# Scores in quarters of the array, six stacking transfers a turn, and a new order of the engines' turns in a cross-attention and gated-FFN kernel

## Chip, cores and metric

One core of a Trainium2 chip. The metric is the device time in microseconds of one execution. Below, a *turn* is one pass of the hand-written software pipeline of the first part of the kernel.

## The reference

`x` is 128 sequences of 64 rows of 128 numbers, `ctx` the same shape. For each sequence:

```
q = LN(x) @ Wq.T + bq;  k = ctx @ Wk.T + bk;  v = ctx @ Wv.T + bv       # 16 heads of 8
x = x + softmax(q k^T / sqrt(8)) v @ Wo.T + bo
y = LN(x)
for side in (out, in):                       # "gated bottleneck"
    c = grouped_conv(y) -> 32 numbers a row;  c = batchnorm over all 8192 rows
    score[side] = softmax(gelu(c) @ lin.T + b) ;  keep the 32 largest of 128 a row
x = x + (y @ W) * score_out_kept + (y * score_in_kept) @ W + bias
```

The batch norm needs the mean and variance over all rows, so the kernel has two parts: attention and the convolution for all groups, then the gates.

## The kernel before

The 128 sequences are 16 groups of eight; a group is four pairs `p`, each with two halves `a`, so 512 rows. A turn `t` of `for t in range(FIRST, LAST + 1)` (t = -3 to 18) works on several groups at once: it loads and prepares group t+2 and t+3, takes row maxima of group t, does the softmax of group t-1, output and second norm of group t-2, and the convolution of group t-3. Each engine has its own loop over the turns with its steps in an order written out by hand; semaphores tie them.

Scores need more than bf16, so q and k are split in three bf16 parts each (by `split_keys`, `split_queries` on POOL, the first two groups' queries on DVE). `write_parts` (L260) writes the parts to a scratch in DRAM and `stack` (L275) reads them back so that the contraction dimension of one matmul holds (part, element of the head) pairs: RUNS = (3, 2, 1) runs of parts, 24, 16 and 8 rows, for both halves `a`, 96 rows in all. Queries (`qst`) have 16 heads x 256 rows in a line, 8 KB. Keys (`kst`) hold the two halves side by side, so each key line lands in pieces of 128 bytes; the rows of the other half are zero, which is what the memsets of `kst` at the start are for. Three such stacks rotate.

`query_side` (L364) makes scores with queries in the rows, 8 calls a turn, each 4 heads x 2 pairs = 8 matmuls that write the column halves of one bank; DVE takes row maxima (`row_max`, L784), which are split (`max_parts`), turned (`turn_max`, L375), copied by ACT (`max_out`) and sent by a DMA from ACT's queue (L609) into four more rows of `qst`, against rows of -1 in `kst`. `key_side` (L320), 4 calls of 16 matmuls of 100 x 128 weights, then makes scores minus maximum with keys in the rows, and ACT takes the exponential (`exp_half`, L568). `values` (L335) multiplies by the values, `turn_attn` (L344) and `out_proj` (L350) give the output, DVE adds (`residual`) and takes the second norm's statistics. `keys` (L384), `queries` (L390), `values_in` (L396) and `convolve` (L412) share the bank `ps_proj`; `turn_x` (L420), `turn_x2` (L405) and `turn_max` share `ps_turn`. POOL makes 1/sqrt(var) with two chains of four instructions a turn (`rstd`), one for each norm.

SP's turn, in order: load ctx of t+3 (L226) and x of t+5 (L222), stack keys then queries of t+1 (twelve issues), write the parts of t+2 (four issues). SP's queue takes one issue after the other.

PE's turn in the order of the trace: row, row, column, queries; x2 turned, attention turned, values; row, row, column, ... and so four times, one of the other steps in each quarter.

After the turns come the batch norm, the gelu (L689) and 16 rounds of gates in which DVE finds the 32 largest by `max` (L926) and `match_replace` (L935).

Of the kernel before, what the change touches and what calls it, by code (L numbers as in the profile page):

```python
# [7 lines left out]
F32 = mybir.dt.float32  # L8
# [15 lines left out]
RUNS = (3, 2, 1)  # L24
ROWS = sum(RUNS) * DH
STRIDE = 4
MROWS = 2 * ROWS
KROWS = MROWS + 4
# [10 lines left out]
STACK = 16 * 2 * len(RUNS)  # L39
WRITES = 16 * 2  # L40
RESTS = 10


def spread(a, n):

    start = {3: 0, 2: 1, 1: 1 + STRIDE * 2 * DH}[n] + 2 * a
    return slice(start, start + STRIDE * (n * DH - 1) + 1, STRIDE)

# [7 lines left out]
def build(nc, x, ctxT, wq, wk, wv, wo, bqk, bv, bo, bf, ffn_w, conv, gate_cols, lin_w, ident, minus_rows, ones_row, out):  # L56
    with ExitStack() as ctx:
# [14 lines left out]
        qst = [sb(f"qst{s}", [128, HEADS, HALF], BF16) for s in range(STACKS)]  # L72
        kst = [sb(f"kst{s}", [128, HEADS, PAIRS, 2, SEQ], BF16) for s in range(STACKS)]
        cT = [sb(f"cT{s}", [128, PAIRS, 2 * SEQ]) for s in range(CTX_RING)]
# [19 lines left out]
        ag1 = sb("ag1", [128, PAIRS, 2])  # L94
        ag2 = sb("ag2", [128, PAIRS, 2])
        ve1 = sb("ve1", [128, PAIRS])
        ve2 = sb("ve2", [128, PAIRS])
        rs1 = sb("rs1", [128, PAIRS])
        rs2 = sb("rs2", [128, TILES])
        nm1 = sb("nm1", [128, PAIRS])  # L100
        nm2 = sb("nm2", [128, TILES])
# [17 lines left out]
        gcol = sb("gcol", [2 * GATES, 3])  # L119
        half_neg = sb("half_neg", [128, PAIRS])  # L120
# [4 lines left out]
        for s in range(2):  # L125
            room = kst[s][:, :, :, :, :].bitcast(F32).rearrange("r h p a m -> r (h p a m)")
# [6 lines left out]
        q_scratch = [nc.dram_tensor(f"q_scratch{s}", (2, PARTS, 128, HALF), BF16).ap() for s in range(2)]  # L133
        k_scratch = [nc.dram_tensor(f"k_scratch{s}", (2, PARTS, 128, HALF), BF16).ap() for s in range(2)]
# [10 lines left out]
        ps_row = [ps(f"ps_row{i}", [128, 4, 2, SEQ]) for i in range(2)]  # L145
# [4 lines left out]
        ps_logits = [[b[:, :, :, :].rearrange("q h a t -> q (h a t)").rearrange("q (t c) -> q t c", t=2) for b in ps_row],  # L150
                     [b[:, :, :].rearrange("q h t -> q (h t)").rearrange("q (t c) -> q t c", t=2) for b in ps_col]]
# [4 lines left out]
        id_in, qk_in, rest_in, rows_in = sem("id_in"), sem("qk_in"), sem("rest_in"), sem("rows_in")  # L156
        x_in = [sem(f"x_in{s}") for s in range(4)]
        ctx_in = [sem(f"ctx_in{s}") for s in range(CTX_RING)]
        q_moved = [sem(f"q_moved{s}") for s in range(STACKS)]
        k_moved = [sem(f"k_moved{s}") for s in range(STACKS)]  # L160
# [18 lines left out]
        dve_half, dve_idb, dve_zero, dve_frame = sem("dve_half"), sem("dve_idb"), sem("dve_zero"), sem("dve_frame")  # L179
        dve_ab, dve_ve2, dve_nm2 = sem("dve_ab"), sem("dve_ve2"), sem("dve_nm2")  # L180

        gp_rs1, gp_rs2, gp_split, gp_xb, gp_bn = (sem(f"gp_{n}") for n in ("rs1", "rs2", "split", "xb", "bn"))
        gp_zero = sem("gp_zero")
# [33 lines left out]
        def _(sp):  # L217
# [6 lines left out]
            def load_ctx(g):  # L224
                wait(sp, pe_v, g - CTX_RING + 1)
                sp.dma_start(cT[g % CTX_RING][:, :, :], ctxT[:, g]).then_inc(ctx_in[g % CTX_RING], 16)  # L226
# [3 lines left out]
            for dst, src in ((wk_sb, wk), (bqk_sb, bqk), (wq_sb, wq)):  # L230
                sp.dma_start(dst[:, :], src).then_inc(qk_in, 16)
            sp.dma_start(idf[:, :], ident).then_inc(id_in, 16)
            load_x(1)
            load_ctx(1)
# [4 lines left out]
            for s in range(STACKS):  # L239

                if s == 1:
                    sp.wait_ge(gp_zero, 1)
                else:
                    sp.wait_ge(dve_zero, s // 2 + 1)
                if s == 2:
                    load_x(2)
# [884 lines left out]
```

## Time and profile before

| | |
|---|---|
| time, median of 2 runs | 552.2 us (550.72 to 553.69) |
| profiled execution, its own time | 557.29 us |
| its span | 555.5 us |
| busy PE, DVE, ACT, POOL | 413.5, 440.2, 375.7, 322.6 us |
| first query-side scores (turn 0) | 35.1 us |
| first gelu of the gates' part | 307.8 us |

The shares are over the whole span, in which two parts with different limits follow each other; a stretch has to be read by itself.

### The profile page before, as it was taken

The page shows a single profiled execution, that of the slowest core. Times are in us where ns is not written, and L with a number is a line of the kernel's source. Part 1 is how long each engine was busy: PE and PEld are TensorE (multiplying, and loading weights), DVE is VectorE, ACT ScalarE, POOL GpSimd, SP SyncE. Part 2 cuts the span into 40 slices and gives each one's busy share as a digit, 9 for nine tenths or more (in the row PEclk, how much of TensorE's full clock was granted, in tenths as well). Part 3 has the DMA queues.
Part 4 walks back from the last instruction along what each step waited for, and adds up shares of the span by engine and source line. Part 5 has one row for each costly group of instructions (what it writes and reads, how often), then busy time and mean ns, then how long its engine had stood idle before and what let it go on. Part 6 is the DMA issues. An engine that isn't in the chain of part 4 may idle for free.

```text
span 555.5 us, 15584 instructions
## 1 busy us (share of the span) xinstructions
PE 413.5 (74%) x5186; PEld 321.9 (58%) x5186; DVE 440.2 (79%) x2180; ACT 375.7 (68%) x1058; POOL 322.6 (58%) x390
## 2 busy tenths in 40 slices
PE   3466999999999899999994666666666666666642
PEld 1234877777777677778772445554455555554431
DVE  7643487777777667677453699999999999999997
ACT  3424488788887688877374997666766666666673
POOL 7456578777777677772110026665566666666662
PEclk9997699999999899999698555555555555555556
DMA  5888777888887887777000000000000000000001
GB/s 136 171 207 207 186 167 171 192 195 195 197 202 190 199 174 180 166 164 164 11 5 1 0 2 19 19 19 21 19 20 20 19 21 1 19 21 19 19 20 38
DMA packets 138679, 52.78 MB, mean 95 GB/s; under 512 B 105114, under 2 KB 130907, under 8 KB 137051
## 3 DMA queue, kind: packets, MB, share of 16 engines
q1 hardware_dynamic: 136424, 51.27, 38.2%
q8 instruction: 41, 0.67, 0.5%
q10 hardware_dynamic: 2176, 0.52, 0.5%
q14 instruction: 38, 0.31, 0.2%
HBM read 34.47 MB, written 16.78 MB: 92 GB/s over the span
## 4 chain that ended last, share of the span: by engine, by line
DVE 42%; SPq 22%; PE 15%; DMA 9%; ACT 6%; issue 4%; POOL 2%; DVEq 0%; ACTq 0%; POOLq 0%
DVE kst L935 22%; SPq L275 20%; DVE top_next L926 12%; DVE top_first L926 5%; PE ps_pv L335 4%; DMA k_scratch<-k_parts 4%; DMA qst<-q_scratch 3%; PE ps_col L320 3%; DMA qst<-mT 2%; PE ps_row L364 2%; ACT gates L689 2%; SPq L260 1%; PE ps_mix L350 1%; ACT x2n L573 1%; PE ps_proj L390 1%
## 5 line engine op out<-in xcount | busy, mean ns | idle before, releaser
L784 DVE TENSOR_REDUCE m<-ps_row 128x8 f32<-128x512 f32 x128 | 82.4, 686 | 59.9 <-PE ps_row L364 59.8
L935 DVE MATCH_REPLACE8 kst<-top_next,kst 128x128 f32<-128x128 f32 x384 | 110.3, 474 | 0.0
L568 ACT ACTIVATE pT<-ps_col 128x512 f32<-128x512 f32 x128 | 68.7, 589 | 33.4 <-PE ps_col L320 33.4
L926 DVE MAX8 top_next<-kst 128x8 f32<-128x128 f32 x384 | 87.3, 470 | 0.0
L935 DVE MATCH_VALUE_LOAD kst<-top_next,kst 128x8 f32 x384 | 84.7, 278 | 0.0
L335 PE MATMUL ps_pv<-vx,pT 128*64 128x18 f32 x2048 | 74.8, 215 | 0.0
L335 PEld LDWEIGHTS ps_pv<-vx,pT 128*64 128x64 f32 x2048 | 68.4, 143 | 7.3 <-issue 5.8
L525 PE MATMUL ps_proj<-wf_sb,x2T 128*128 128x128 f32 x128 | 33.2, 441 | 45.3 <-ACT x2T L722 45.3
L573 ACT ACTIVATE x2n<-xr,nm,rs 128x128 f32<-128x128 f32 x128 | 52.6, 490 | 10.9 <-POOL nm L984 9.0
L525 PEld LDWEIGHTS ps_proj<-wf_sb,x2T 128*128 128x128 f32 x128 | 28.5, 327 | 51.7 <-ACT x2T L722 51.7
L364 PE MATMUL ps_row<-kst,qst 96*64 96x128 bf16 x1024 | 43.4, 230 | 11.3 <-DMA qst<-q_scratch 11.2
L1050 POOL TENSOR_SCALAR neg_max<-top_first 128x4 f32<-128x4 f32 x32 | 7.1, 223 | 73.7 <-DVE top_first L926 73.7
L320 PEld LDWEIGHTS ps_col<-qst,kst 100*128 100x128 bf16 x1024 | 35.5, 101 | 22.7 <-issue 12.4
L320 PE MATMUL ps_col<-qst,kst 100*128 100x64 bf16 x1024 | 43.3, 198 | 5.8 <-DMA qst<-mT 5.8
L702 ACT ACTIVATE kst<-kst,neg_max 128x128 f32<-128x128 f32 x128 | 39.1, 392 | 5.7 <-DVE kst L935 5.7
L364 PEld LDWEIGHTS ps_row<-kst,qst 96*64 96x64 bf16 x1024 | 33.9, 117 | 15.5 <-DMA qst<-q_scratch 13.8
L745 ACT ACTIVATE k<-ps_mix,rsum 128x128 f32<-128x128 f32 x60 | 17.2, 369 | 32.5 <-PE ps_mix L541 32.5
L541 PE MATMUL ps_mix<-wf_sb,q 128*128 128x128 f32 x120 | 31.1, 441 | 10.3 <-ACT q L741 10.3
L1060 POOL TENSOR_TENSOR kst<-kst 128x1024 f32<-128x1024 f32 x15 | 35.4, 2357 | 2.8 <-ACT kst L702 2.7
L541 PEld LDWEIGHTS ps_mix<-wf_sb,q 128*128 128x128 f32 x120 | 26.7, 327 | 16.3 <-ACT q L741 16.3
L980 POOL TENSOR_TENSOR rs<-ve,half_neg 128x4 f32<-128x4 f32 x31 | 32.2, 1038 | 4.5
L536 PE MATMUL ps_pv<-idf,kst 128*128 128x128 f32 x60 | 16.3, 427 | 24.0 <-POOL kst L1064 24.0
(125 smaller groups left out, 1099.1 us busy)
## 6 DMA issues: line engine op xcount, KB each, us to landing
k_scratch<-k_parts SPq DMA_DIRECT2D x32, 192.0 KB, 2.9
q_scratch<-q_parts SPq DMA_DIRECT2D x32, 192.0 KB, 3.1
kst<-k_scratch SPq DMA_DIRECT2D x32, 192.0 KB
qst<-q_scratch SPq DMA_DIRECT2D x32, 192.0 KB
xr<-in_x_dram SPq DMA_DIRECT2D x16, 256.0 KB, 4.3
cT<-in_ctxT_dram SPq DMA_DIRECT2D x16, 256.0 KB, 3.5
kst<-k_scratch SPq DMA_DIRECT2D x32, 128.0 KB
qst<-q_scratch SPq DMA_DIRECT2D x32, 128.0 KB
```

The source lines that it names most:

```text
L275: sp.dma_start(dst, src).then_inc(moved[d], 16)
L320: mm = pe.matmul(ps_col[pp][:, hh, :], k_cols(s, KROWS, h, p), qst[s][0:KROWS, h, p * SEQ:(p + 1) * SEQ], start=True, stop=True)
L335: mm = pe.matmul(pv_flat[pp * SEQ:(pp + 1) * SEQ, h * 2 * VW:(h + 1) * 2 * VW], pT[:, 2 * j + pp, hh, :], vx[s][:, 2 * hp + pp, h, :], sta ...
L364: mm = pe.matmul(ps_row[b % 2][pp * SEQ:(pp + 1) * SEQ, hh, :, :], qst[s][0:MROWS, h, p * SEQ:(p + 1) * SEQ], k_cols(s, MROWS, h, p), star ...
L525: mm = pe.matmul(ps_proj[:, p * DIM:(p + 1) * DIM], x2T[:, p * 128:(p + 1) * 128], wf_sb[:, :], start=True, stop=True)
L541: mm = pe.matmul(ps_mix[:, p * DIM:(p + 1) * DIM], xsT[:, p * 128:(p + 1) * 128], wf_sb[:, :], start=True, stop=True)
L568: act.activation(pT[:, b % PT_RING, :, :], ps_col[b % 2][:, :, :], ACT.Exp, scale=SCALE).then_inc(act_exp, 1)
L573: ins = act.activation(dst[:, p, :], xr[:, PAIRS * g + p, :], ACT.Identity, bias=nm[:, n:n + 1], scale=rs[:, n:n + 1])
L702: return act.activation(part, part, ACT.Exp, bias=neg_max[s][:, n:n + 1])
L784: dve.tensor_reduce(m32[:, b // 4, :, 4 * j:4 * j + 4].rearrange("q a h -> q h a"), ps_row[b % 2][:, :, :, :], AX.X, ALU.max).then_inc(dve ...
L926: ins = dve.max(top[:, n, :], src)
L935: ins = dve.match_replace(picked[s][:, p, cols], top[:, n, :], src, PICKED)
```

## The change

- **Stacks.** One tensor `stacks[s]` holds queries and keys side by side, `[128, 2, 16, 256]`. Half `a` takes the rows 64a to 64a+49: three runs of two parts each, `RUNS = ((MID, MID), (HIGH, MID), (MID, HIGH))`, 48 rows, and two rows of maxima against -1. Each `stack` transfer fills 16 rows of both at once; six a turn instead of twelve. No zero rows are needed, so the memsets go.
- **Scores.** Each head and pair is made for each half by itself: weights of 48 (50) rows x 64 columns, 64 moving columns, on one quarter of the array; four in a row on four quarters. 128 matmuls for each side and turn instead of 64. `ps_row[a]` and `ps_col[a]` are the halves' banks, so a call takes both banks and waits for both.
- **Maxima** go out from SP (`maxima`), two transfers of 2 rows for each half of the pairs: the second half of group t-1 ahead of the stacking, the first half of group t ahead of the writes. ACT issues none.
- **Convolution** in two matmuls of 256 columns, on two column halves; ACT adds the bias in two steps; `gcol` is doubled.
- **Roots.** One chain on POOL for both norms (first norm of t+4 with second norm of t-2).
- **Start.** The first keys are split on DVE; wk, bqk, wq are loaded from ACT's queue; the first norm's root has the short path that the last one has.
- **Order** of all engines' turns; `bank_free` works out which use of a shared bank comes before.

```diff
-RUNS = (3, 2, 1)
+RUNS = ((MID, MID), (HIGH, MID), (MID, HIGH))
-        qst = [sb(f"qst{s}", [128, HEADS, HALF], BF16) for s in range(STACKS)]
-        kst = [sb(f"kst{s}", [128, HEADS, PAIRS, 2, SEQ], BF16) for s in range(STACKS)]
+        stacks = [sb(f"stacks{s}", [128, 2, HEADS, HALF], BF16) for s in range(STACKS)]
...
-            def stack(g, scratch, done, moved, to_keys):
+            def stack(g, a):
                 s, d = g % 2, slot(g)
+                wait(sp, k_out[s], WRITES * (g // 2 + 1))
+                wait(sp, q_out[s], WRITES * (g // 2 + 1))
+                wait(sp, pe_col, 8 * (g - STACKS + 1))
+                for run, (q_first, k_first) in enumerate(RUNS):
+                    step = PARTS + k_first - q_first
+                    src = scratch[s][a, q_first:q_first + 2 * step].rearrange("(k n) (i h) t -> k n i h t", k=2, h=HEADS)[:, 0:2]
+                    rows = slice(a * 64 + run, a * 64 + run + len(RUNS) * (2 * DH - 1) + 1, len(RUNS))
+                    sp.dma_start(stacks[d][rows, :, :, :].rearrange("r k h t -> r k (h t)"),
+                                 src.rearrange("k n i h t -> (n i) k (h t)")).then_inc(moved[d], 16)
+
+            def maxima(g, hp):
+                wait(sp, act_mT, 2 * g + hp + 1)
+                wait(sp, pe_col, 8 * (g - STACKS + 1))
                 for a in range(2):
+                    rows = slice(a * 64 + ROWS, a * 64 + KROWS)
+                    sp.dma_start(qst[slot(g)][rows, :, hp * 128:(hp + 1) * 128],
+                                 mT[a * 2 * HEADS:(a + 1) * 2 * HEADS, hp, :]).then_inc(m_moved[hp][slot(g)], 16)
 
             for t in range(FIRST, LAST + 1):
-                if 2 <= t + 3 < GROUPS:
+                if 3 <= t + 3 < GROUPS:
                     load_ctx(t + 3)
                 if 3 <= t + 5 < GROUPS:
                     load_x(t + 5)
+                if there(t - 1):
+                    maxima(t - 1, 1)
                 if there(t + 1):
-                    wait(sp, act_mT, 2 * t)
-                    wait(sp, pe_col, 8 * (t - 1))
-                    stack(t + 1, k_scratch, k_out, k_moved, True)
-                    stack(t + 1, q_scratch, q_out, q_moved, False)
+                    stack(t + 1, 0)
+                    stack(t + 1, 1)
+                if there(t):
+                    maxima(t, 0)
                 if there(t + 2):
...
+            def query_side(g, hp, j):
+                s = slot(g)
+                if hp == 0 and j == 0:
+                    wait(pe, moved[s], STACK * uses(g))
+                wait(pe, dve_max, 8 * g + 4 * hp + 2 * j)
+                for hh in range(HEADS // 2):
+                    h = j * (HEADS // 2) + hh
+                    for pp, a in ((0, 0), (1, 1), (1, 0), (0, 1)):
+                        rows = slice(a * 64, a * 64 + ROWS)
+                        cols = slice((2 * hp + pp) * SEQ, (2 * hp + pp + 1) * SEQ)
+                        mm = pe.matmul(ps_row[a][pp * SEQ:(pp + 1) * SEQ, hh, :], qst[s][rows, h, cols], kst[s][rows, h, cols],
+                                       start=True, stop=True)
+                        if hh == HEADS // 2 - 1 and pp != a:
+                            mm.then_inc(pe_row, 1)
...
-                pe.matmul(ps_proj[0:2 * GATES, :], conv_sb[:, :], x2T[:, :], start=True, stop=True).then_inc(pe_conv, 1)
+                for half in range(2):
+                    mm = pe.matmul(ps_proj[half * 64:half * 64 + 2 * GATES, 0:HALF], conv_sb[:, :],
+                                   x2T[:, half * HALF:(half + 1) * HALF], start=True, stop=True)
+                mm.then_inc(pe_conv, 1)
```

`key_side` has the same form as `query_side`, with `kst` as weights, 50 rows and `ps_col`, and waits for `act_exp` 8g + 4hp + 2j. PE's new turn is: values(t-2,1,1), key(t-1,0,0), query(t,0,0); turn_max(t-1,1), queries(t+2), out_proj(t-2,0); key(t-1,0,1), query(t,0,1); turn_x2(t-3), turn_attn(t-2,1), values_in(t), out_proj(t-2,1), turn_max(t,0); query(t,1,0), key(t-1,1,0); values(t-1,0,0), values(t-1,0,1), convolve(t-3); query(t,1,1), key(t-1,1,1); turn_x(t+3), keys(t+3), turn_attn(t-1,0), values(t-1,1,0).

## Rows read from the trace of the kernel before

**Rows 1.** Stretches: us, then busy us of each engine, clock, DMA share, GB/s

```profile
35.10:68.70 33.60, 28.45 (x380) 21.71 (x381) 15.56 (x44) 16.10 (x33) 20.15 (x27) 0.75 0.83 204
68.70:265.60 196.90, 185.93 (x3784) 149.14 (x3782) 144.71 (x459) 153.02 (x336) 140.39 (x201) 0.99 0.78 181
265.60:307.80 42.20, 32.04 (x496) 24.46 (x496) 18.85 (x64) 21.73 (x45) 4.98 (x10) 0.79 0.01 3
...
400.00:500.00 100.00, 64.17 (x217) 51.52 (x218) 100.00 (x665) 68.57 (x260) 62.83 (x56) 0.50 0.05 17
```

**Rows 2.** The page's chain that ended last, by line

```profile
DVE kst L935 22%; SPq L275 20%; DVE top_next L926 12%; DVE top_first L926 5%; PE ps_pv L335 4%; DMA k_scratch<-k_parts 4%; DMA qst<-q_scratch 3%; PE ps_col L320 3%; DMA qst<-mT 2%; PE ps_row L364 2%; ACT gates L689 2%; SPq L260 1%; PE ps_mix L350 1%; ACT x2n L573 1%; PE ps_proj L390 1%
```

**Rows 3.** SP's queue in a turn, then single pieces of the chain

```profile
99.82 6.77 SPq L275 DMA_DIRECT2D kst<-k_scratch  x6
106.64 3.95 SPq L275 DMA_DIRECT2D qst<-q_scratch  x6
...
114.67 6.70 SPq L275 DMA_DIRECT2D kst<-k_scratch  x6
...
109.97 3.37 DMA qst<-q_scratch
...
115.50 2.22 SPq L275
...
124.33 1.01 SPq L275
```

**Rows 4.** DMA packets of the page

```profile
DMA packets 138679, 52.78 MB, mean 95 GB/s; under 512 B 105114, under 2 KB 130907, under 8 KB 137051
```

**Rows 5.** PE in one turn: start, us, instruction, count, idle before

```profile
113.39 0.41 PE L364 MATMUL ps_row<-kst,qst 96*64 96x128 bf16 x8 [0.60 <-DMA qst<-q_scratch]
...
113.39 0.64 PE L364 MATMUL ps_row<-kst,qst 96*64 96x128 bf16 x16 [0.60 <-DMA qst<-q_scratch]
113.95 0.64 PE L320 MATMUL ps_col<-qst,kst 100*128 100x64 bf16 x16
114.43 1.10 PE L390 MATMUL ps_proj<-xnT,wq_sb 128*128 128x512 f32 x2
...
121.11 1.04 PE L412 MATMUL ps_proj<-x2T,conv_sb 128*64 128x512 f32 x2
122.08 0.64 PE L320 MATMUL ps_col<-qst,kst 100*128 100x64 bf16 x16
...
126.81 1.13 PE L335 MATMUL ps_pv<-vx,pT 128*64 128x18 f32 x32
128.70 0.64 PE L364 MATMUL ps_row<-kst,qst 96*64 96x128 bf16 x16 [0.76 <-DMA qst<-q_scratch]
```

**Rows 6.** ACT's issue of the maxima

```profile
113.47 0.56 ACTq L609 DMA_DIRECT2D qst<-mT  x1
```

**Rows 7.** The start: DVE, ACT, SP and PE

```profile
1.71 3.47 DVE L839 MEMSET kst<- 128x4096 f32 x1 [0.82 <-issue]
...
16.49 0.43 DVE L817 CAST q_parts<-q 128x512 bf16<-128x512 f32 x1
...
18.86 0.89 SPq L260 DMA_DIRECT2D q_scratch<-q_parts  x2
...
22.55 5.88 SPq L275 DMA_DIRECT2D kst<-k_scratch  x6
28.47 3.94 SPq L275 DMA_DIRECT2D qst<-q_scratch  x6
...
35.07 1.06 PE L364 MATMUL ps_row<-kst,qst 96*64 96x128 bf16 x16 [2.88 <-DMA qst<-q_scratch]
```

**Rows 8.** The first gelu, on ACT

```profile
307.83 0.81 ACT L689 ACTIVATE gates<-gates,gate_ab 64x512 f32<-64x512 f32 x1 [1.27 <-DVE gate_ab L904]
```

**Rows 9.** Transfers of the maxima in the chain: start, us

```profile
76.18 3.37 DMA qst<-mT
...
166.94 4.41 DMA qst<-mT
```

More of the change, by code:

```diff
@@ L304, in _, with bank_free @@
         def _(pe):
-            def k_cols(s, rows, h, p):
-                return kst[s][0:rows, h, p, :, :].rearrange("r a m -> r (a m)")
+            IN_TURN = ((act_mT, -1, 2, 2), (act_x2T, -3, 1, 1), (act_mT, 0, 1, 2), (act_xT, 3, 1, 1))
+            IN_PROJ = ((act_q, 2, 1, 1), (act_v, 0, 1, 1), (act_conv, -3, 1, 1), (act_k, 3, 1, 1))
+            IN_MIX = ((dve_x1, -2, 1, 2), (act_attnT, -2, 2, 2), (dve_x1, -2, 2, 2), (act_attnT, -1, 1, 2))
+            def bank_free(users, me, g):
+                t = g - users[me][1]
+                for back in range(me - 1, me - 1 - 8 * len(users), -1):
+                    left, d, first, each = users[back % len(users)]
+                    before = t + back // len(users) + d
+                    if there(before):
+                        pe.wait_ge(left, first + each * before)
+                        return
             def key_side(g, hp, j):
@@ new lines, in ff_rows_out, with gates_out @@
+            def ff_rows_out(g):
+                wait(act, pe_x2T, g + 1)
+                wait(act, pe_conv, g)
+                act.activation(x2T[:, :], ps_turn[:, :], ACT.Copy).then_inc(act_x2T, 1)
+            def gates_out(g):
+                if g == 0:
+                    act.wait_ge(rest_in, 16 * RESTS)
+                wait(act, pe_conv, g + 1)
+                for half in range(2):
+                    rows = slice(half * 64, half * 64 + 2 * GATES)
+                    g0 = g * GTOK + half * HALF
+                    ins = act.activation(gates[0:2 * GATES, g0:g0 + HALF], ps_proj[rows, 0:HALF], ACT.Identity, bias=gcol[rows, 0:1])
+                ins.then_inc(act_conv, 1)
@@ L651, in _ @@
                     max_out(t, 0)
-                if f:
-                    if t == 3:
-                        act.wait_ge(rest_in, 16 * RESTS)
-                    wait(act, pe_conv, t - 2)
-                    g0 = (t - 3) * GTOK
-                    act.activation(gates[0:2 * GATES, g0:g0 + GTOK], ps_proj[0:2 * GATES, :], ACT.Identity,
-                                   bias=gcol[:, 0:1]).then_inc(act_conv, 1)
-                if d:
+                if there(t - 3):
+                    gates_out(t - 3)
@@ L1019, in _ @@
             pool.wait_ge(dve_half, 1)
[L1020 to L1025 removed]
+            for t in range(FIRST - 1, LAST + 1):
+                if there(t):
+                    add_bias(t)
+                if t > FIRST + 1 and there(t + 2):
                     split_keys(t + 2)
```

553 lines of the change are left out of this document (257 added, 296 removed).

## Prediction

> **What bounds the kernel now.** I first read the stretches [rows 1]. From 307.8 us on the kernel works on the gates: DVE is busy 100.00 us of 100, its top-k rounds are the largest entry of the chain that ended last [rows 2], and the change leaves that part alone. What can move lies before it: 35.1 us up to the first query-side scores, turns 0 and 1 (33.6 us), thirteen turns in 196.9 us, 15.15 us each, and a tail of 42.2 us.
>
> In the thirteen turns no engine is full by its busy share except PE (185.93 of 196.90 us), while the chain names SP's queue at L275 [rows 2]. So I read the two side by side. SP issues without a pause [rows 3]: keys' stacking 6.77 us, queries' 3.95 us, writes and loads the rest, and the next turn's stacking begins at 114.67, 14.85 us after the last one. Single key-stacking issues take up to 2.22 us where the six query ones take 0.66 each, at most 1.01; each key row lands in 64 pieces of 128 bytes, 98,304 of the 105,114 packets under 512 B by count of the program [rows 4]. The last query transfer takes 3.37 us and PE starts the next turn when it has landed. PE, for its part, works from 113.39 to 127.94 us almost without a gap, 14.5 us, and then waits 0.76 us for that transfer [rows 5]. The reader is to see two near-equal bounds: SP with its transfers near 15, and PE at 14.5 right behind. Freeing SP alone is worth 0.6 us a turn.
>
> **The change part by part.** Everything is summed against the profiled execution, 557.3 us (span 555.5 and 1.8 around it), 5.1 us above the median of 552.2.
>
> *Stacking.* Twelve issues (6.77 + 3.95 us) become six of 16 rows by two long pieces of 8 KB. At a query issue's 0.66 us six take 4.0, at its worst 6.1 us; I take 4.2. The bytes stay. Four issues of maxima come to SP, two a turn for each half, 0.6 us each (ACT's issue of one takes 0.56 [rows 6]): +2.4 us. Writes and loads stay near 4.0 us (110.6 to 114.67). SP has then 4.2 + 2.4 + 4.0 = 10.6 us a turn and isn't the bound. ACT loses two issues of 0.56 us plus their gaps, and gains some 0.3 us for the gate bias in two halves (an estimate); it was busy 153.02/13 = 11.8 us a turn beside the issues, so it ends near 12.1. The maxima's two waits in SP now stand ahead of the stacking and of the writes: stacking of group t+1 waits for turn t's second maximum, at 2 to 2.5 us of the turn, then is issued by 8 and lands by 11, before 14. The writes wait for the first half's maximum at 9, land by 15.5, and are wanted at about 17. Both have cover.
>
> *Scores in quarters.* Two calls of L364 (16 matmuls of 128 columns) take 0.56 us start to start, one call of L320 (16 of 64 columns) 0.48 us [rows 5]; four of each are 4.16 us a turn. After, there are eight calls of 32 matmuls with 64 columns: per head four, one on each quarter. Call the time of four T; the turn spends 64 T. No row shows a quarter at work. Bounds from the nearest rows: the pair of L364 matmuls on two column halves takes 0.56/8 = 70 ns with the change of form in it, and (0.64 - 0.41)/4 = 57 without; L320's take 0.48/16 = 30 ns each, one behind the other. If four quarters overlap as fully as two halves seem to, T lies between 28 (half of the 57, for half the columns) and 60 ns; if every matmul costs 28 ns in turn, T is 112. A call of L320 lasts 0.64 us both behind L364 and behind the 0.97 us of the convolution [rows 5], in which its instructions could all be fetched ahead; that speaks for a limit in the array, not in issuing, and quarters take such a limit away. I take T = 55, close to the 57 of the nearest row with tiles side by side: 3.5 us.
>
> For the other end, the Trainium skill, TensorEngine Tiling, Instruction Overhead, says that a matmul with one free column takes as long as one with sixty, and TensorE: Matmul & The Clock Gate ("Wait — 56ns, not 53.3ns?") puts the least distance between starts at about 25 ns however small the matmul is. Read as a limit of the whole engine this speaks against the change; it would make an estimate of T = 100 ns. The same page (The mechanism, in Part 3) has tiles of different rows starting about 4 ns apart, which would let T be that of one tile. No row here decides between them.
>
> *Convolution in halves.* L412 takes 0.97 us (121.11 to 122.08). Two halves on two column halves with 256 columns each: 0.5 us if side by side, 1.0 if not. I take 0.5, a gain of 0.5, because L364's pairs do run so.
>
> *Turn order.* PE's other work stays. For changes of form and waits I add 0.6 us: forms change about as often as now, at 0.1 us each, but two calls wait for both banks at once. PE's turn is then 14.5 - 4.16 - 0.5 + 0.6 + 64 T = 10.4 + 64 T = **14.0 us** at T = 55 ns. DVE (144.71/13 = 11.1 us) and POOL (140.39/13 = 10.8) keep clear of it; one chain of roots instead of two takes work off POOL, which nobody waits for long: 0. Thirteen turns give 13 x (14.0 - 15.15) = **-15 us**; bounds of T = 40 and 70 ns: -27 and -2.
>
> *Start.* The three memsets of the stacks go, one of which holds DVE from 1.71 to 5.18 and others until the query split begins at 16.49 [rows 7]. The first queries leave ACT about 2 us earlier by my estimate, near 12.9, since the statistics behind the first memset come about 1 us earlier and the root is handed over directly. The split on DVE takes 2.4 us as before (16.49 to 18.86), the keys' 2.4 us go ahead of it while DVE would wait; done near 15.4, so the writes of the queries go at 15.5 instead of 18.86; landing 3.4 us, stacking from 19 to 23.2, landed by 26, where now its two parts start at 22.55 and 28.47 and PE begins at 35.07. That is **-9 us** (-5 to -11).
>
> *Turns 0 and 1*, 33.6 us now, wait for SP too: stacking of group 1 then starts at about 26.5, is landed at 34, and turn 2 begins near 53 instead of 68.7. Beyond the 9 above **-7 us** (-2 to -9).
>
> *Tail.* It is a row of hand-overs between PE, ACT and DVE, without transfers; fewer scores' microseconds: **-1 us** (0 to -3). The gelu at 307.83 [rows 8] moves by the whole sum.
>
> Sum: -15 - 9 - 7 - 1 = **-32 us**, profiled 525, median **520 us**. With the bounds of this case alone: 510 to 538.
>
> **The rivals.** *Small matmuls go one behind the other* (T = 112 ns). The turn is 10.4 + 7.2 = 17.6 us: 13 x 2.45 = +32, tail +3, start -9: +26 us, **578 us**, slower. It decides from T near 80 ns on, where the turn is 15.6 and the start's gain is used up. For it: all paces in these rows are 28 to 30 ns per matmul, whatever the form. Against it: the pace doesn't change when PE had time to fetch ahead. This is what the skill's 25 ns rule would do here; the price is from the rows.
>
> *A wait takes the place of SP's bound.* The second half's maxima leave SP at about 3.7 us of the turn, and PE wants them at about 7. They landed 3.37 and 4.41 us after the issue began, with ACT's queue to themselves [rows 9]; at 4.4, with stacking of 1.5 MB close behind them, PE waits 1.1 us a turn and the turn is 15.1 as before: only start and turns 0 and 1 are gained, -16 us, **536 us**. For it: the 4.41 us [rows 9] and a DMA share of 0.78 [rows 1]. Against: the long pieces need less of the DMA engines, and the wait is shorter than the slack at the lower landing time.
>
> *Quarters are faster than taken* (T = 30). PE needs 12.3 us, ACT with 12.1 comes beside it, and the turn is 12.9: 13 x -2.25 - 16 - 3 = -48 us, **504 us**.
>
> **How the numbers follow.** The forecast has 0.50, small matmuls in a row 0.20, the new wait 0.15, fast quarters 0.15. Two per cent, about what a measurement of this kernel can tell from no change, is 541 and 563 us. Faster: 0.50 + 0.15, and 0.09 of the new wait: 0.74. Slower: 0.17 of the 0.20, the rest being T between 80 and 90: 0.17. Within: 0.09. The range 502 to 560 takes in the forecast, the new wait, fast quarters but for their end, and leaves out most of the slow case.
>
> **What the profile after would show.** Right: SP with idle time ahead of its waits for the maxima; six L275-like issues of 0.6 to 0.8 us; the first scores at about 26 us; a call of 32 quarter matmuls in 0.44 us; turns of 14.0 us with PE over 95% busy; the gelu at about 276; DVE's part unchanged. Wrong: such a call taking 0.8 us or more (first rival), PE idle ahead of the key side of the second half behind the maxima's transfer (second), or calls of 0.25 us and ACT without gaps (third). If the first scores don't start before 31 us the start was mis-sized.

## The result, and the profile after

| | before | after |
|---|---|---|
| time, median | 552.73 us of 10 runs (547.02 to 556.31) | 650.64 us of 11 runs (643.01 to 660.19) |
| ratio | | 1.173, 95% interval 1.167 to 1.180: slower |
| profiled execution, its span | 557.3, 555.5 us | 663.5, 661.4 us |
| up to the first scores | 35.1 us | 33.6 us |
| turns 0 and 1 | 33.6 us | 40.7 us |
| thirteen turns | 196.9 us | 295.1 us |
| tail to the first gelu | 42.2 us | 43.4 us |
| gates' part | 247.7 us | 248.6 us |

The forecast was 520 us, 502 to 560. The differences (-1.5, +7.1, +98.2, +1.2, +0.9) add up to the 105.9 us between the spans; nearly all of it is in the thirteen turns, 22.7 us each instead of 15.15. The profiled execution of after is one of its slower runs, so that the profiles lie 8 us further apart than the medians.

The first view is the stretches, as in [rows 1]: us, then busy us of PE, PEld, DVE, ACT, POOL, then clock, DMA share and GB/s.

```profile
33.60:74.30 40.70, 27.24 (x581) 19.53 (x585) 16.66 (x44) 14.55 (x30) 23.15 (x30) 0.73 0.81 166
74.30:369.40 295.10, 224.14 (x5482) 179.13 (x5474) 149.77 (x457) 160.14 (x348) 126.38 (x158) 0.70 0.65 121
369.40:412.80 43.40, 32.11 (x705) 25.81 (x693) 19.99 (x68) 24.26 (x52) 4.97 (x10) 0.66 0.02 4
500.00:600.00 100.00, 64.56 (x219) 51.49 (x218) 100.00 (x666) 70.16 (x265) 60.93 (x55) 0.50 0.05 19
```

No engine is full in the second line. PE has 71 us without work (11 before), and its work has grown to 224.14 us from 185.93 at a granted clock of 0.70 instead of 0.99. Then the page: chain by engine and by line, which answers to [rows 2], instruction fetches (q8), landing times, and the packets, which answer to [rows 4].

```profile
PE 40%; DVE 36%; issue 14%; ACT 5%; DMA 4%; SPq 1%; POOL 0%; ACTq 0%; DVEq 0%; POOLq 0%
DVE stacks L977 18%; PE ps_pv L356 12%; DVE top_next L968 10%; PE ps_col L339 4%; PE ps_proj L406 4%; PE ps_row L385 4%; DVE top_first L968 4%; PE ps_proj L400 3%; PE ps_mix L370 3%; PE ps_turn L440 2%; PE ps_proj L415 2%; ACT gates L711 2%
...
q8 instruction: 58, 0.95, 0.7%
...
stacks<-scratch SPq DMA_DIRECT2D x96, 256.0 KB, 7.8
scratch<-k_parts SPq DMA_DIRECT2D x32, 192.0 KB, 5.0
...
DMA packets 41223, 52.95 MB, mean 80 GB/s; under 512 B 6106, under 2 KB 31899, under 8 KB 38043
```

SP has left the chain (L275 and L260, 21% in [rows 2]; 1% now), and in its place stands "issue": time in which an engine waited for nothing that the profile shows. The small packets are gone as planned, yet a transfer takes 7.8 us to land. Where "issue" lies one sees on PE's timeline (start, us, instruction, count, idle before), beside SP's queue in the same turn, which answers to [rows 5] and [rows 3]:

```profile
125.81 0.45 PE L385 MATMUL ps_row<-stacks 48*64 48x64 bf16 x32
126.09 0.46 PE L339 MATMUL ps_col<-stacks 50*64 50x64 bf16 x32
126.48 2.05 PE L356 MATMUL ps_pv<-vx,pT 128*64 128x18 f32 x64
128.37 0.63 PE L432 MATMUL ps_proj<-x2T,conv_sb 128*64 128x256 f32 x4
128.93 0.44 PE L385 MATMUL ps_row<-stacks 48*64 48x64 bf16 x32
135.56 0.65 PE L339 MATMUL ps_col<-stacks 50*64 50x64 bf16 x32 [6.19 <-issue]
...
200.23 0.38 PE L385 MATMUL ps_row<-stacks 48*64 48x64 bf16 x24
207.18 0.32 PE L385 MATMUL ps_row<-stacks 48*64 48x64 bf16 x8 [6.57 <-issue]
```

```profile
119.25 1.29 SPq L276 DMA_DIRECT2D stacks<-mT  x2
120.65 4.17 SPq L268 DMA_DIRECT2D stacks<-scratch  x6
128.96 1.35 SPq L276 DMA_DIRECT2D stacks<-mT  x2
130.43 0.94 SPq L254 DMA_DIRECT2D scratch<-k_parts  x2
131.48 1.01 SPq L254 DMA_DIRECT2D scratch<-q_parts  x2
```

SP behaves as forecast, with idle time. PE stops for 6 us, once even between the 24th and the 25th matmul of one call, where no semaphore stands. I counted PE's instructions in the trace, weight loads, matmuls and waits: from 60 to 370 us every idle time of PE of over 1 us falls on a distance of a whole multiple of 256 instructions from the last one (14 among the 53 such block ends up to the first gelu, 74 us in all). PE's 58 fetches of 0.95 MB are 16,384 bytes each, which fits its 14,865 recorded instructions (2 x 7266 and 333 others) in blocks of 256. The fetch of the next block begins about when PE enters the present one, or later; over the first part at most 0.1 us before (1.4 us at most in any kernel below):

```
PE enters block   fetch of the next begins   lasts   PE enters next block   idle ahead of it
   119.77                120.94              0.98        126.11                 none
   126.11                132.47              1.68        135.56                 6.19
   149.09                158.09              1.55        160.86                 8.02
lag from entry to fetch, whole first part: before median 0.7, at most 2.3 us; after 1.6, at most 9.0 us
```

At 126.11 us the fetch waits 6.4 us, until the stacking transfers issued from 120.65 on have all but drained (their last packet ends at 133.1). The Trainium skill, Runtime: NRT & Kernel Launch, Instruction fetch mechanics, describes these blocks of 16 KiB and calls their cost "mostly hidden"; in the trace of before that holds, in this one it doesn't.

The packets of 8 KB, of which the stacking consists, have a median of 913 ns, against 388 before; the six transfers of a turn take 11.4 us from first to last packet (the median over the turns; 10.8 to 12.4). The rows that they replace stood otherwise: the old kernel spread them four partitions apart (its `STRIDE = 4`), and its six transfers of queries drained in 4.5 to 5.2 us with half the bytes. The new rows are three apart. The start shows the same, in the chain, which with SP's row answers to [rows 7]; the gelu of [rows 8] has moved to 412.8 us:

```profile
13.99 0.70 ACT q L597
...
19.94 0.71 SPq L268
...
23.24 10.21 DMA stacks<-scratch
33.45 0.14 issue
33.59 0.64 PE ps_row L385 x25
```

### The profile page after: what moved, and what is told of

Read it like the earlier page. It is cut to its first block, busy times and chain, and to the rows that moved or that the text cites. A ratio compares the mean times of both kernels' runs of the same rounds, so it can differ in the third digit from the quotient of the medians.

```text
span 661.4 us, 19633 instructions
## 1 busy us (share of the span) xinstructions
PE 450.2 (68%) x7266; PEld 351.3 (53%) x7266; DVE 441.2 (67%) x2184; ACT 383.6 (58%) x1074; POOL 305.0 (46%) x342
## 4 chain that ended last, share of the span: by engine, by line
PE 40%; DVE 36%; issue 14%; ACT 5%; DMA 4%; SPq 1%; POOL 0%; ACTq 0%; DVEq 0%; POOLq 0%
DVE stacks L977 18%; PE ps_pv L356 12%; DVE top_next L968 10%; PE ps_col L339 4%; PE ps_proj L406 4%; PE ps_row L385 4%; DVE top_first L968 4%; PE ps_proj L400 3%; PE ps_mix L370 3%; PE ps_turn L440 2%; PE ps_proj L415 2%; ACT gates L711 2%; DMA stacks<-scratch 2%; PE ps_proj L432 1%; PE ps_mix L364 1%
## 5 line engine op out<-in xcount | busy, mean ns | idle before, releaser
L977 DVE MATCH_REPLACE8 stacks<-top_next,stacks 128x128 f32<-128x128 f32 x384 | 111.0, 489 | 0.0
L968 DVE MAX8 top_next<-stacks 128x8 f32<-128x128 f32 x384 | 87.9, 484 | 0.0
L977 DVE MATCH_VALUE_LOAD stacks<-top_next,stacks 128x8 f32 x384 | 86.3, 293 | 0.0
L385 PE MATMUL ps_row<-stacks 48*64 48x64 bf16 x2048 | 35.9, 217 | 31.2 <-issue 25.6
L339 PE MATMUL ps_col<-stacks 50*64 50x64 bf16 x2048 | 36.2, 219 | 23.8 <-issue 19.1
L339 PEld LDWEIGHTS ps_col<-stacks 50*64 50x64 bf16 x2048 | 29.0, 131 | 38.3 <-issue 30.8
L385 PEld LDWEIGHTS ps_row<-stacks 48*64 48x64 bf16 x2048 | 28.6, 131 | 34.9 <-issue 30.3
L724 ACT ACTIVATE stacks<-stacks,neg_max 128x128 f32<-128x128 f32 x128 | 39.1, 392 | 5.8 <-DVE stacks L977 5.8
L400 PE MATMUL ps_proj<-cT,wk_sb 128*128 128x512 f32 x32 | 29.5, 1024 | 10.8 <-DMA wq_sb<-in_wq_dram 5.6
L1098 POOL TENSOR_TENSOR stacks<-stacks 128x1024 f32<-128x1024 f32 x15 | 35.3, 2355 | 2.8 <-ACT stacks L724 2.7
```

Of the source, the lines that this page charges most:

```text
L339: mm = pe.matmul(ps_col[a][pp * SEQ:(pp + 1) * SEQ, hh, :], kst[s][rows, h, cols], qst[s][rows, h, cols], start=True, stop=True)
L385: mm = pe.matmul(ps_row[a][pp * SEQ:(pp + 1) * SEQ, hh, :], qst[s][rows, h, cols], kst[s][rows, h, cols], start=True, stop=True)
L400: pe.matmul(ps_proj[:, :], wk_sb[:, :], cT[g % CTX_RING][:, :, :, :].rearrange("c a p m -> c (a p m)"), start=True, stop=True).then_inc(pe ...
L724: return act.activation(part, part, ACT.Exp, bias=neg_max[s][:, n:n + 1])
L968: ins = dve.max(top[:, n, :], src)
L977: ins = dve.match_replace(picked[s][:, p, cols], top[:, n, :], src, PICKED)
```

## The experiments

The queue of the fetches, the stops in it and the packets' durations are read from the trace record by record, alike for each kernel.

Two questions follow: why do the packets take more than twice as long, and is the late fetch their doing, or that of PE's denser program? The traces have 855 instructions of PE a turn instead of 595; the expectations below say 906 and 650, both too many, but the difference is right. A ratio is to the time of before in the same group of runs: 548.94 us for two queues, rows over all partitions, one head and eight rows, 548.98 for rows four apart, for before with its matmuls halved, for two under way and for both, 556.60 for the two with three under way, 557.56 for neighbouring rows, 552.73 for after. These differ by up to 9 us, so smaller differences between groups say nothing. In the table "turn" is the mean of the thirteen; "stops" counts those of over 1 us at block ends, from 40 us to the first gelu, and has the sum of all of over 0.5 us beside it; "lag" is that of the fetches.

```
kernel                      time    ratio  turn   8 KB    stops     lag, median  first
                            us             us     ns      (sum us)  and longest  scores
before                      552.7   1.000  15.14   388     0          0.7  2.3    35.1
after                       650.6   1.173  22.70   913    14 (75)     1.6  9.0    33.6
two queues                  636.4   1.155  21.4    761    12 (43)     1.8  8.7    32.7
rows over all partitions    595.9   1.081  18.2    626    15 (35)     1.6  5.2    31.2
one head stacked            551.2   1.004  14.26   898     2 (9)      1.3  6.1    33.1
eight rows a transfer       597.5   1.084  17.8    441     4 (10)     1.4  5.0    35.3
rows four apart             581.6   1.059  17.36   611    12 (31)     1.8  4.8    32.7
before, matmuls halved      559.3   1.016  15.83   407     0          0.7  2.2    34.8
two under way               600.1   1.090  18.42   587     5 (11)     1.3  4.1    35.3
four apart and two          573.8   1.042  16.24   418     3 (7)      1.3  3.4    34.6
four apart and three        566.6   1.019  16.06   538    10 (20)     1.6  4.8    33.4
three, maxima between       597.8   1.079  18.65   608     2 (8)      1.6  5.3    33.3
neighbouring rows           692.7   1.244  24.36  1078    15 (114)    1.5 10.6    36.0
```

**Two queues.** Half 1's stacking is issued by ACT.

```diff
-                    stack(t + 1, 1)                # SP
+                    stack(t + 1, 1)                # ACT, ahead of queries_out
```

> The transfers of half a=1 are issued from ACT's queue, at the same point of the turn, so that both halves of the partitions are filled at once. Theory A (each stacking transfer writes one half of the partitions and so runs at half rate, 912 ns median for a piece of 8 KB against 391 before; the backlog of 10 us delays the fetch of PE's instructions, and PE stands 5 to 8 us every third or fourth block of 256 instructions): pieces back near 450 ns, backlog 5 to 6 us, stalls of 2 us or less, about 570 us. Theory B (906 instructions of PE a turn instead of 650 are more than the fetch can bring, whatever the transfers do): about 650 us as the changed kernel. If two queues are served one after the other, 650 as well, with pieces at 900 ns.

636.36 us, 1.155 (1.137 to 1.173) of 548.94, far from the 570 of theory A. A second queue makes the packets 17% shorter in the median, but the six transfers still take 10.7 us from first to last packet instead of 11.4; the stops fall by 32 us. The queue's order has a share, but isn't what makes a transfer slow.

**Rows over all partitions.** A transfer's 16 rows stand eight apart, over both halves.

```diff
-                    rows = slice(a * 64 + run, a * 64 + run + len(RUNS) * (2 * DH - 1) + 1, len(RUNS))
+                    first = 2 + 3 * a + run
+                    rows = slice(first, first + 8 * (2 * DH - 1) + 1, 8)
```

> The same six transfers in the same order from the same source, but their 16 rows lie 8 partitions apart over all 128 instead of 3 apart within one half; the contraction then mixes rows, so the scores are not the reference's. The three memsets of the stacks come back (the unused rows must be zero), worth some 8 us at the start. Theory A: pieces at 390 to 450 ns, six transfers drained in 5 to 6 us, the wait of a block of PE's instructions 5 us at most and the stalls 2 us or less, turns near 15 us, 550 to 575 us. Theory B: stalls and time as in the changed kernel, 650 to 660 us.

595.91 us, 1.081 (1.060 to 1.103). The bytes, the pieces and the issues are as they were; the places in SBUF changed, and with them the memsets of the stacks came back, which can only cost time. Some 50 us came back (an estimate from the ratios). The cause of the slow packets is in the rows' places. The time is above the 550 to 575 of theory A: stops of 35 us are left.

**One head stacked.** From the third group on a transfer brings one head of sixteen.

```diff
+                    heads = slice(0, HEADS if g < STACKS else 1)
-                    sp.dma_start(stacks[d][rows, :, :, :].rearrange("r k h t -> r k (h t)"),
+                    sp.dma_start(stacks[d][rows, :, heads, :].rearrange("r k h t -> r k (h t)"),
...
```

> From group 3 on the stacking transfers bring one head of 16 (a sixteenth of the bytes, the other heads keep an older group's rows, so the scores are not the reference's); issues, semaphores and PE's instructions stay. Theory A: no PE stall over 1 us at a block's end, turns of 13 to 14.5 us set by PE or ACT, 515 to 535 us. Theory B: stalls stay, over 630 us. It also gives PE's own turn: by the forecast 14.0 us.

551.16 us, 1.004 (0.998 to 1.011). The stretch of thirteen turns and one turn of PE:

```profile
71.70:257.10 185.40, 176.11 (x5492) 143.43 (x5481) 152.05 (x457) 157.78 (x347) 127.51 (x160) 0.96 0.32 90
```

```profile
157.57 0.45 PE L340 MATMUL ps_col<-stacks 50*64 50x64 bf16 x32
157.90 0.45 PE L386 MATMUL ps_row<-stacks 48*64 48x64 bf16 x32
158.28 0.24 PE L395 MATMUL ps_turn<-idb,m_parts 128*64 128x128 bf16 x1
...
167.02 0.68 PE L433 MATMUL ps_proj<-x2T,conv_sb 128*64 128x256 f32 x4
167.63 0.45 PE L386 MATMUL ps_row<-stacks 48*64 48x64 bf16 x32
...
172.05 0.45 PE L340 MATMUL ps_col<-stacks 50*64 50x64 bf16 x32
```

This is the changed kernel with nearly no stacking traffic: 14.26 us a turn where the forecast had 14.0. The pair of calls takes 0.33 + 0.38 = 0.71 us start to start; in the trace of after, one call follows the other in 0.28 us (125.81 and 126.09): T = 35 ns for four quarters, 44 with the changes of form. Against it the kernel after loses 109.7 us in the same stretch: 61.7 in idle time (71.0 against 9.3), and 48.0 in which PE is busy for longer with the same matmuls, at a clock of 0.70 instead of 0.96. The kernel as a whole is no faster than before. Its start still holds the slow transfers (first scores at 33.1, turns 0 and 1 38.6 us, and the longest lag and the longer stop of the table's row); what the new form would win with these gone too, no run shows.

**Eight rows a transfer.** Twelve transfers of half the size.

```diff
-                                 src.rearrange("k n i h t -> (n i) k (h t)")).then_inc(moved[d], 16)
+                    for n in range(2):             # rows of part n only
+                        sp.dma_start(..., src[:, n].rearrange("k i h t -> i k (h t)")).then_inc(moved[d], 16)
```

> Each stacking transfer is split in two of 8 rows, twelve a turn. The Trainium skill (DMA: Bandwidth & Descriptors, on why a DMA increments its semaphore by 16) has 8 rows on 8 of the 16 DMA engines. Theory A: eight engines move everything, 8 ports at one engine each, so pieces take 450 ns but there are twice as many on an engine: the drain stays near 10 us; if the instruction fetch rides on one of the eight engines that are now free of stacking, the stalls go nonetheless and the time falls to 560 to 590 us; if it rides on one of the loaded ones, 650 us or more. Theory B: 650 us.

597.54 us, 1.084 (1.074 to 1.095), a little above the 560 to 590 of the better case. The packets are down to 441 ns and the stops to 10 us, though the twelve transfers take 11.4 to 13.5 us from first to last packet, no less than the six of after. So it isn't the length of the drain alone that delays a fetch. Whether it is that SP's twelve issues take 8.44 us and less stands in the queue at once, or that eight of the DMA engines are free of stacking, as the expectation has it, this run can't tell. Now SP is full, and PE waits for the maxima that stand behind twelve issues, a wait at the place where the forecast's second rival had one; SP's queue, and the waits of 120 to 300 us (total, times, longest):

```profile
196.00 1.28 SPq L278 DMA_DIRECT2D stacks<-mT  x2
197.40 8.44 SPq L270 DMA_DIRECT2D stacks<-scratch  x12
205.94 1.32 SPq L278 DMA_DIRECT2D stacks<-mT  x2
```

```profile
PEld ps_col L341 <- DMA stacks<-mT: 12.9, 6, 3.8
```

**Rows four apart.** Each half keeps its partitions; the 16 rows are four apart instead of three, the maxima stand in rows 3 and 7, the matmuls go over 64 rows, and the memsets of the stacks are back.

```diff
-                    rows = slice(a * 64 + run, a * 64 + run + len(RUNS) * (2 * DH - 1) + 1, len(RUNS))
+                    rows = slice(a * 64 + run, a * 64 + run + 4 * (2 * DH - 1) + 1, 4)
```

> The kernel after, with the 16 rows of each stacking transfer four apart instead of three (rows 64a+run+4i), the maxima in the rows 3 and 7 of each half, and all matmuls of the scores over 64 rows, with memsets of the stacks for the unused rows. The query side so also subtracts the maxima that an earlier group left in the stack, which changes the reference point of its row maxima; that part of the computation is different. The bytes, the six issues and the number of engines per transfer stay. Theory A (the rate of a stacking transfer is set by how many of its rows share one port of SBUF, and PE stands at the end of every 256 instructions because their successors are fetched behind those transfers): at most two rows a port instead of three, so 8 KB packets take about 600 ns instead of 913, six transfers drain in about 7 us instead of 10.6, the stalls shrink to 1 to 3.5 us, turns about 18 us instead of 22.7, time about 590 us. Theory B (the rate depends on the bytes and rows alone, or on all 128 partitions being used as in the experiment with rows over all partitions): packets stay near 900 ns and the time near 650 us.

Two runs, 581.57 and 600.76 us, against 548.98. They lie 3.3% apart, so no interval can be given, and the table has the first, which is the profiled one. Packets 611 ns, the six transfers 7.4 to 8.4 us, stops more than halved; one of them:

```profile
219.33 0.43 PE L388 MATMUL ps_row<-stacks 64*64 64x64 bf16 x17 [3.34 <-issue]
```

One partition more of spacing is worth some 43 us by the slower and 63 by the faster of the two runs (an estimate from the ratios). It isn't the use of all 128 partitions, which theory B had. This is also the old kernel's spacing.

**Neighbouring rows.** The opposite test.

```diff
-                    rows = slice(a * 64 + run, a * 64 + run + len(RUNS) * (2 * DH - 1) + 1, len(RUNS))
+                    rows = slice(a * 64 + 16 * run, a * 64 + 16 * run + 16)
```

> The kernel after, with the 16 rows of each stacking transfer next to each other (rows 64a+16run+i) instead of three apart. Queries and keys move together, so the scores are the same; bytes, pieces, issues and order stay. Theory A (the Trainium skill, SBUF - State Buffer, Door 1: The DMA port swizzle: each four neighbouring partitions share one port): 16 neighbouring rows reach four ports with four rows each, so a packet of 8 KB takes 4/3 of the time it took with at most three rows a port, about 1200 ns instead of 913; six transfers drain in about 14 us instead of 10.6, stalls at block ends grow to 7 to 11 us, turns above 25 us, time 690 to 750 us. Theory B (what slows the packets is the spacing of the rows, or two 8 KB pieces a row, and neighbouring rows are no worse): packets at or below 913 ns, time at or below 650 us.

692.69 us, 1.244 (1.223 to 1.265) of 557.56. Landing, and PE's longest stop between 200 and 240 us:

```profile
stacks<-scratch SPq DMA_DIRECT2D x96, 256.0 KB, 9.0
scratch<-k_parts SPq DMA_DIRECT2D x32, 192.0 KB, 7.5
```

```profile
216.69 0.32 PE L385 MATMUL ps_row<-stacks 48*64 48x64 bf16 x8 [9.46 <-issue]
```

The packets take 1078 ns in the median, 7% of them 1200 or more; the six transfers 13.5 us in the median over the turns (12.7 to 13.9). With at most two, three and four rows on what the rule calls a port, the medians are 611 (626), 913 and 1078 ns and the drains 8.0 (8.2), 11.4 and 13.5 us. The order is that of the rule, the last step smaller (18% for an expected 33%, in the median and in the drain alike). The Trainium skill, SBUF — State Buffer, Door 1: The DMA port swizzle, gives 27.2 GB/s a port; an estimate from it is 602, 904 and 1205 ns. This case agrees closely with the first two, where six transfers are queued at once.

**Before, with its matmuls halved.** Now the other question: PE's program as dense as after, the transfers as before.

```diff
-                        mm = pe.matmul(ps_col[pp][:, hh, :], k_cols(s, KROWS, h, p),
-                                       qst[s][0:KROWS, h, p * SEQ:(p + 1) * SEQ], start=True, stop=True)
+                        for c in (0, SEQ // 2):
+                            mm = pe.matmul(ps_col[pp][:, hh, c:c + SEQ // 2], k_cols(s, KROWS, h, p),
+                                           qst[s][0:KROWS, h, p * SEQ + c:p * SEQ + c + SEQ // 2], start=True, stop=True)
```

> The kernel before with its old stacking transfers, but every matmul of the scores cut in two along its moving columns (query side 2 x 64 columns, key side 2 x 32): 128 matmuls and 256 PE instructions more a turn, some 906 as in the kernel after, all else as before. Theory A (a fetch is late because the stacking transfers' backlog is ahead of it): the fetches of PE's instructions lag at most 2.3 us as before, no stall over 1.5 us at the block ends; the turn grows only by the extra matmuls, at 0 to 28 ns each 0 to 3.6 us, so 15.2 to 18.5 us; time 550 to 600 us. Theory C (PE eats its instructions faster than they can be fetched, whatever the transfers do): stalls of 3 us and more at most block ends, 10 us or more a turn, turns above 20 us, time above 620 us.

559.26 us, 1.016 (0.999 to 1.032). Chain, fetches and the thirteen turns:

```profile
PE 43%; DVE 41%; ACT 5%; SPq 4%; DMA 3%; issue 2%; POOL 1%; DVEq 0%; ACTq 0%; POOLq 0%
...
q8 instruction: 57, 0.93, 0.7%
```

```profile
66.80:272.60 205.80, 204.05 (x5446) 170.81 (x5445) 141.38 (x456) 154.66 (x336) 140.18 (x201) 0.99 0.75 177
```

As many fetches as after, with the DMA share at 0.75, and not one stop: PE is busy 204.05 of 205.80 us. A program as dense as this costs nothing in fetches by itself, nor does it beside a DMA as busy as this. Theory C falls.

**Two under way.** SP issues a stacking transfer when the one before the last has landed.

```diff
+                    i = 3 * a + run
+                    if i >= 2:
+                        wait(sp, moved[d][i % 2], STACK // 2 * (uses(g) - 1) + 16 * (i // 2))
```

> The kernel after, but SP issues a stacking transfer only when the one before the last has landed, so at most two are under way; rows, bytes and count stay. Theory A: a fetch of PE's instructions waits behind at most two transfers, 3.5 us instead of up to 9, so the stalls at block ends fall from 5 to 8 us to at most 3.5 us, and most to below 2. SP is held for about 9 us by the six transfers and becomes the next bound at about 9 + 2.4 + 4 = 15.5 to 17 us a turn. Turns 17 to 19 us, time about 590 us. Theory D (the stalls come from the share of the DMA engines' or SBUF's time that the slow transfers take, not from the queue in front of the fetch): the same bytes at the same rate give the same stalls of 5 to 8 us, and the time stays at 650 us or grows by the waits of SP.

600.14 us, 1.090 (1.075 to 1.105). Rows, bytes and sizes are those of after and the DMA share of the turns is nearly so, 0.63 against 0.65; the queue in front of a fetch is shorter:

```profile
71.20:310.50 239.30, 199.21 (x5469) 159.28 (x5461) 153.68 (x459) 159.48 (x348) 128.79 (x160) 0.83 0.63 152
```

```profile
201.09 10.87 SPq L271 DMA_DIRECT2D stacks<-scratch  x6
212.07 1.35 SPq L279 DMA_DIRECT2D stacks<-mT  x2
```

The longest lag falls from 9.0 to 4.1 us, the stops from 75 to 11 us in all. Theory D falls in the form that it has above: the same bytes don't give the same stops, and it is the backlog that holds the fetch. What is left is SP's own hold, 10.87 us for the six. The median packet is down to 587 ns with the rows as they were, while a pair of transfers by itself still takes 3.1 to 4.3 us from first to last packet and all six 12.6: the duration of a packet shows the place of its rows only between kernels that queue alike, and the drain is the safer measure.

**Both.**

> The two edits before together: rows four apart and at most two stacking transfers under way (the same part of the computation is different as in the kernel with rows four apart). Theory A: a fetch waits behind at most 2 x 1.2 = 2.4 us, no more than before the change, so stalls nearly vanish (none over 2 us); SP is held 7 to 8 us by the stacking and stays below 15 us a turn. Turns 14.5 to 16 us, time about 550 to 565 us. Theory D: no better than the better of the two alone, near 590 us.

573.82 us, 1.042 (1.026 to 1.059): better than either, short of the 550 to 565 expected. SP and PE:

```profile
205.27 8.47 SPq L274 DMA_DIRECT2D stacks<-scratch  x6
213.84 1.36 SPq L282 DMA_DIRECT2D stacks<-mT  x2
```

```profile
216.95 0.44 PE L345 MATMUL ps_col<-stacks 64*64 64x64 bf16 x32 [1.05 <-DMA stacks<-mT]
```

The stops at block ends are 7 us in all; PE waits for the maxima behind SP's 8.47 us of paced stacking.

**Three under way**, and then **the maxima between the halves** of the stacking:

```diff
+                    if a == 1:
+                        wait(sp, moved[d][run], STACK // 3 * (uses(g) - 1) + 16)
```

> Rows four apart as before, but up to three stacking transfers under way instead of two (a transfer of half 1 waits for the same one of half 0). Theory A with a backlog that must stay short: a fetch waits behind at most 3 x 1.2 = 3.6 us, of which the block's own time at this pace (3.3 to 5 us) covers most, so stalls stay below 2 us and rare; SP is held 6 to 7 us by the stacking instead of 8.5, its turn shrinks from 16.3 to 14.5 to 15.2 us, and the time falls to 550 to 560 us. If instead the backlog must be two or less, stalls of 2 to 4 us come back as with rows four apart and no limit (31 us in all), and the time is 575 to 590 us.

566.59 us, 1.019 (1.011 to 1.027) of 556.60, the best of the versions that move all the bytes, and still slower than before by the interval, though by under 2%. Ten small stops are back (20 us): between the two outcomes that were expected.

```diff
                 if there(t + 1):
                     stack(t + 1, 0)
-                    stack(t + 1, 1)
                 if there(t):
                     maxima(t, 0)
+                if there(t + 1):
+                    stack(t + 1, 1)
```

> The kernel before this one with the first half's maxima issued between the two halves of the stacking instead of behind both. In the kernel with two under way PE waited 1.05 us and more for these maxima at the first key side of a turn, because they left SP only behind the six transfers. Theory A: this wait goes, PE is then fed but for the fetches, turns 14.2 to 14.8 us, time 540 to 550 us. Theory E (the order doesn't matter, since the transfer of the maxima itself then queues behind the stacking packets): the maxima land as late as before, turns and time as in the kernel before this one.

597.80 us, 1.079 (1.070 to 1.088): both theories miss, the order matters and for the worse. SP and PE:

```profile
200.68 3.15 SPq L273 DMA_DIRECT2D stacks<-scratch  x3
206.71 1.36 SPq L281 DMA_DIRECT2D stacks<-mT  x2
208.24 1.84 SPq L273 DMA_DIRECT2D stacks<-scratch  x3
```

```profile
215.01 0.66 PE L392 MATMUL ps_row<-stacks 64*64 64x64 bf16 x32 [1.75 <-DMA stacks<-scratch]
```

SP stands idle from 203.8 to 206.7 us for the maxima of this turn, the second half of the stacking waits behind that, and PE for its landing.

## Why the prediction was wrong

**The bound now** was read rightly as far as the runs show: with PE's program made denser and nothing else, before takes 15.83 us a turn with PE busy 204.05 of 205.80. SP's costs came as forecast: six issues took 4.17 us (4.2 forecast), its maxima 1.29 + 1.35 (2.4), writes and loads 4.0 to 4.4 (4.0).

**The step that failed** is in *Stacking*: "The bytes stay", and with it "issued by 8 and lands by 11, before 14". The bytes stayed, the time to move them didn't. I priced a transfer by the cost of its issue alone, with the landing of the old query rows, and took long pieces for cheap ones; where the rows land wasn't asked. From the last issue to the last packet the forecast had 3 us; in the turn shown above it is 8.3 (124.8 to 133.1), and the six need 11.4 us to drain. That in itself still fits a turn; what doesn't is that the fetches of PE's instructions wait behind it. The forecast had PE's stream as given and named no resource that it shares with the transfers. The experiments that bear this out are the three that change the rows' places (1.059 and 1.081 for the better, with the memsets back, and 1.244 for the worse, with nothing else changed), the one that changes the backlog (stops 75 to 11 us) and the one that changes the density alone (no stops).

**A second cost was not named either**: the granted clock. It goes from 0.99 to 0.70 in the turns, between its levels of 2.4 GHz (1.00) and 1.2 GHz (0.50). It falls where PE has stood still: ten stops in the thirteen turns last over 5 us, and within about 4 us of the beginning of each the clock is at the lower level. On both sides of the stop that ends at 135.56:

```profile
125.60:129.40 3.80, 3.73 (x165) 3.15 (x166) 3.60 (x18) 3.42 (x8) 0.00 (x0) 1.00 0.97 138
135.50:141.00 5.50, 5.44 (x72) 3.89 (x73) 0.00 (x0) 3.64 (x8) 1.17 (x2) 0.50 0.31 106
```

Ahead of it the 32 matmuls of a call last 0.46 us, behind it 0.65. With fewer stops the clock is higher: 0.83 with two transfers under way, 0.96 with nearly no stacking, in the stretches above. I put the 48 of the 110 us by which PE's work grew down to the clock; no run changes it by itself.

**Scores in quarters** were mis-sized on the safe side: T = 35 ns, 44 with the changes of form, instead of 55. The first rival (T = 112) is refuted: four quarters start within 35 ns. So is the least distance of 25 ns that the Trainium skill, TensorE: Matmul & The Clock Gate ("Wait — 56ns, not 53.3ns?"), has, when it is read as a limit of the whole engine. **Convolution**: 167.02 to 167.63, 0.6 us, for 0.5. **PE's turn** of 14.0 us was 14.26 with the traffic nearly away. That it comes so close is partly luck: at T = 44 the sum gives 10.4 + 2.8 = 13.2, so the rest of the turn, with its waits, took 1 us more than the 10.4, and the two misses cancel. **Sums**: the bounds of T give -28 and -3 for the thirteen turns by the forecast's own formula, not -27 and -2, and all its stated bounds together give 502 to 543 us, not 510 to 538; neither changes the outcome.

**Start**, -9 forecast, -1.5 measured. The chain gives the parts: q left ACT at 14.68 instead of near 12.9, the writes went at 17.08 instead of 15.5, the last stacking issue at about 23.2 as forecast; then 10.21 us of transfer where I had 3. **Turns 0 and 1**, -7 forecast, +7.1 measured: a stop of 6.4 us at a block end, which ends at 66.6, is the largest part of the loss; the rest wasn't traced. **Tail and gates** hardly moved, as forecast.

**The rivals.** None was what happened. The wait on the maxima is real but second: it appears when SP is held (twelve issues; paced transfers). All three, and the forecast, took the stacking transfers as hidden; the case in which they are not was missing, and with it any time above 578 us. The 0.17 for a slower kernel stood on small matmuls in a row, which isn't why it was slower.

## What to carry to other kernels

When a transfer is reshaped, price its drain apart from its issue: count how many of its rows share what the rule above calls a port, and compare the duration of its packets with those of the rows it replaces. Before putting much into a queue at once, ask who else is served behind it: an idle of several microseconds marked "issue" at equal distances in instructions is an instruction fetch that came late, and a burst of slow transfers is where to look. Pacing such a burst took most of the stops away here, but held the queue that paces, and what stood behind it came late.

## What the runs showed of the hardware that was not expected

PE's fetch of a block of 256 instructions starts only about when it enters the block before, so a block that is eaten in 3.2 to 6 us leaves a late fetch no cover; the longest lag followed the backlog in front of it (2.3 us before, 4.1 with two under way, 9.0 after, 10.6 with neighbouring rows). Packets of 8 KB took 388 to 1078 ns by the place of their rows and the number of transfers under way. Four quarter matmuls of 64 columns follow each other in 35 ns. Left open is by what rule a fetch is held behind transfers of another queue. Whether pacing from a queue on which nothing waits would bring the last 1.9% and more was not tried.
